# The end of a recurrent kernel: an earlier load of q, more matmuls on zeros, and a last quarter in two

### What is the reference?

```python
xn = layernorm(x)
# recurrent branch, over time, one state of 1024 a batch
Bx = xn @ W_B.T + b_B
h  = tanh(A * h + Bx[t])          # for every t, A is elementwise
s  = hs @ W_C.T + b_C
# feed-forward branch with binarised weights
z  = gelu(xn @ bw1.T + b1) @ bw2.T + b2
out = x + s * silu(z)
```

### What does the change do?

SyncE's load of q's last half for subtile 31 moves from behind the loop to step `QL_STEP` = 8111, ahead of subtile 30's store at step 8181. TensorE's matmuls on zeros go from 10 to 20; they stand ahead of the waits for q, x and the store of the output buffer, not behind them, and their own wait is for 18 steps before the end instead of 14. The last quarter of the final matmul is cut into two parts of 128 columns, in a bank of its own; the four stores of the last subtile are 256 columns each (before: 512, 256, 256). The adds of the last subtile count on a semaphore of their own.

```diff
+WARM = 20
+WARM_STEPS = 18
+QL_STEP = Q_STEP[NPS - 1] + 16
+LAST_BANK = (0, 7, 4, 6)[_left]
-        FIN = [(256 * n, 256 * (n + 1)) for n in range(4)]
-        fin_ps = [pk[k].ap()[:, 0:256] for k in (5, 1, 2, 3)]
+        FIN = [(0, 256), (256, 512), (512, 768), (768, 896), (896, 1024)]
+        FIN_O = [(0, 256), (256, 512), (512, 768), (768, 1024)]
+        fin_ps = [pk[k].ap()[:, 0:c1 - c0] for k, (c0, c1) in zip((5, 1, 2, 3, LAST_BANK), FIN)]
...
+                if t == QL_STEP:
+                    for e in range(2):
+                        sync.wait_ge(s_qst[e], 8 * NPS)
+                    sync.dma_start(out=qi[1][:, 512:1024], in_=q_d[128 * (NJ - 1):128 * NJ, 512:1024]
+                                   ).then_inc(s_qi[3], 16)
...
-            for e in range(2):
-                sync.wait_ge(s_qst[e], 8 * NPS)
-            sync.dma_start(out=qi[1][:, 512:1024], in_=q_d[128 * j:128 * (j + 1), 512:1024]).then_inc(s_qi[3], 16)
-            for n, (c0, c1) in enumerate(((0, 512), (512, 768), (768, 1024))):
-                sync.wait_ge(s_o, 2 * j + c1 // 256)
+            for n, (c0, c1) in enumerate(FIN_O):
+                sync.wait_ge(s_fo, n + 1 if n < 3 else 5)
...
-            for n in range(5):
-                if n < 4:
+            for n in range(6):
+                if n < 5:
...
+            tensor.wait_ge(s_u[0], c_u(T - WARM_STEPS))
+            for k in range(WARM):
+                tensor.matmul(out=warm_ps, lhsT=zero[:, 0:128], rhs=zero, start=(k == 0), stop=(k == WARM - 1))
             for f in range(2):
                 tensor.wait_ge(s_qi[2 * (j % 2) + f], 16 * (j // 2 + 1))
             tensor.wait_ge(s_xo[j % 2], 16 * (j // 2 + 1))
             tensor.wait_ge(s_y[j % 2], 16 * (j // 2))
-            tensor.wait_ge(s_u[0], c_u(T - 14))
-            for k in range(10):
-                tensor.matmul(out=warm_ps, lhsT=zero[:, 0:128], rhs=zero, start=(k == 0), stop=(k == 9))
+            tensor.wait_ge(s_ex, c_ex(j))
```

More of the change, by code:

```diff
@@ L317 @@
 Y_AT = {OUT_STEP[_j, 15] + 6: _j for _j in range(NJ - 1)}
+Y_AT_LAST = OUT_STEP[NJ - 2, 15] + 6
 Q_AT = {t: h for h, t in Q_STEP.items()}
+QL_STEP = Q_STEP[NPS - 1] + 16
+assert QL_STEP < Y_AT_LAST and OUT_STEP[NJ - 3, 15] < QL_STEP < T - 16
+LAST_BANK = (0, 7, 4, 6)[_left]
 SIGN_AT = {t: n for n, t in SIGN_STEP.items()}
@@ L552, in build_nc @@
         s_ex, s_wcm, s_r, s_o = sm("s_ex"), sm("s_wcm"), sm("s_r"), sm("s_o")
+        s_fo = sm("s_fo")
         s_y = [sm(f"s_y{i}") for i in range(2)]
@@ L670, in _ @@
             sync.wait_ge(s_y[0], 16 * (NJ // 2 + 2))
-            sync.wait_ge(s_y[1], 16 * (NJ // 2))
+            sync.wait_ge(s_y[1], 16 * (NJ // 2 + 1))
         @blk.gpsimd
@@ L1051, in _ @@
                 take_h(w, t0, cnt, bk, p, False)
-            for n in range(5):
-                if n < 4:
+            for n in range(6):
+                if n < 5:
                     i = vector.scalar_tensor_tensor(
-                        out=fin_ps[n], in0=fin_ps[n], scalar=0.5, in1=qi[j % 2][:, 256 * n:256 * (n + 1)],
+                        out=fin_ps[n], in0=fin_ps[n], scalar=0.5, in1=qi[j % 2][:, FIN[n][0]:FIN[n][1]],
                         op0=ALU.mult, op1=ALU.mult)
@@ L1060, in _ @@
                 if n >= 1:
-                    cs = slice(256 * (n - 1), 256 * n)
+                    cs = slice(FIN[n - 1][0], FIN[n - 1][1])
                     i = vector.tensor_tensor(out=yo[j % 2][:, cs], in0=fin_ps[n - 1], in1=xo[j % 2][:, cs], op=ALU.add)
                     i._wait_ge(s_r, 16 * j + n)
-                    i.then_inc(s_o, 1)
+                    i.then_inc(s_fo, 1)
         @blk.scalar
```

### Where does the old version spend its time?

One profiled execution on the slowest core, in us unless ns is written; L12 is line 12 of the kernel. 1 busy time (PEld: TensorE's weight loads), 2 busy tenths in 40 slices (PEclk: granted clock), 3 DMA queues, 4 the chain that ended last, 5 costly groups with the idle time before them and its releaser, 6 DMA issues.

```text
span 3333.1 us, 99044 instructions; the slowest of 8 cores (3322.7 to 3333.1 us)
## 1 busy us (share of the span) xinstructions
PE 2237.6 (67%) x13033; PEld 1377.9 (41%) x13033; DVE 3087.7 (93%) x32627; ACT 3040.7 (91%) x32878; POOL 1200.3 (36%) x1660
## 2 busy tenths in 40 slices
PE   5667745666666667777667777777777767677642
PEld 3444423444444444444444444444444444444421
DVE  7888899999999999999999999999999999999987
ACT  6999989999999999999988888888888888888876
POOL 5655645766665666566301111101111011011110
PEclk7766555777777876777878878878888888887775
DMA  5555423454444444444445454444444445444421
GB/s 169 175 158 172 134 66 81 130 148 143 131 135 146 137 138 136 138 151 144 136 123 160 134 156 134 154 145 142 150 155 137 153 138 161 135 139 145 128 87 48
DMA packets 229272, 457.42 MB, mean 137 GB/s; under 512 B 23542, under 2 KB 56566, under 8 KB 224511
## 3 DMA queue, kind: packets, MB, share of 16 engines
q1 hardware_dynamic: 227244, 448.96, 44.1%
q0 software_dynamic: 1216, 2.11, 0.4%
q10 hardware_dynamic: 150, 0.02, 0.0%
HBM read 394.35 MB, written 58.74 MB: 136 GB/s over the span
## 4 chain that ended last, share of the span: by engine, by line
DVE 57%; ACT 38%; PE 3%; issue 2%; DMA 0%; POOL 0%; DVEq 0%; ACTq 0%; POOLq 0%
DVE pk L981 23%; ACT pk L1109 22%; DVE pk L993 20%; DVE pk L1005 7%; ACT pk L1094 5%; ACT stage L1115 3%; ACT d L1141 3%; ACT thb L1164 2%; ACT h_odd L1158 2%; DVE zb L923 2%; DVE raw L912 2%; ACT raw L1158 1%; DVE hsT L904 1%; ACT stage L1158 1%; DVE xsT L891 1%
## 5 line engine op out<-in xcount | busy, mean ns | idle before, releaser
L993 DVE TENSOR_TENSOR_SCAN pk<-pk,d 128x6 f32<-128x6 f32 (+1 forms) x15456 | 1624.3, 166 | 202.7 <-ACT pk L1109 2.7
L1109 ACT ACTIVATE pk<-pk 128x3 f32<-128x3 f32 (+1 forms) x15453 | 1520.3, 157 | 232.9 <-DVE pk L993 8.8
L1311 PE MATMUL pk<-xfT,w1r 128*128 128x256 bf16 x4096 | 671.9, 319 | 751.3 <-ACT h_odd L1158 376.7
L981 DVE TENSOR_TENSOR_SCAN pk<-pk,d 128x4 f32<-128x4 f32 x12160 | 1147.6, 163 | 16.7 <-ACT pk L1089 0.4
L1094 ACT ACTIVATE pk<-pk 128x2 f32<-128x2 f32 x12156 | 1104.9, 157 | 31.2 <-DVE pk L981 1.7
L1311 PEld LDWEIGHTS pk<-xfT,w1r 128*128 128x128 bf16 x4096 | 429.4, 111 | 942.2 <-issue 847.3
L1005 DVE TENSOR_TENSOR pk<-pk,al 128x64 f32<-128x64 f32 (+2 forms) x2512 | 519.5, 207 | 1.2 <-PE pk L1318 1.2
L837 POOL TENSOR_SCALAR thb<-thb 128x512 f32<-128x512 f32 x64 | 95.5, 1492 | 962.5 <-ACT thb L1164 962.5
L845 POOL TENSOR_TENSOR raw<-raw 128x512 f32<-128x512 f32 x62 | 78.3, 1262 | 766.6 <-DVE raw L912 766.6
L1277 PE MATMUL pk<-xsT,wb_sb 128*128 128x256 bf16 x1984 | 346.8, 334 | 0.0
L1344 PE MATMUL pk<-w2r,h_odd 128*128 128x256 bf16 x2048 | 306.2, 303 | 9.4 <-DMA w2r<-s_d 9.3
(11 more groups left out here) (118 smaller groups left out, 2610.0 us busy)
## 6 DMA issues: line engine op xcount, KB each, us to landing
w1r<-s_d SPq DMA_DIRECT2D x512, 256.0 KB, 3.0
w2r<-s_d SPq DMA_DIRECT2D x512, 256.0 KB, 3.4
raw<-w SPq DMA_DIRECT2D x32, 1024.0 KB, 6.6
xq<-xp SPq DMA_DIRECT2D x32, 512.0 KB, 5.1
s_d<-stage SPq DMA_DIRECT2D x64, 256.0 KB, 3.5
xq<-xm SPq DMA_DIRECT2D x32, 512.0 KB, 4.7
q_d<-qb SPq DMA_DIRECT2D x64, 256.0 KB, 3.5
raw<-xm SPq DMA_DIRECT2D x32, 512.0 KB, 4.5
```

Source lines behind the costliest of these rows:

```text
L981: i = vector.tensor_tensor_scan(out=um_ps(v, t % 8), data0=hm_ps(v, t % 8), data1=d1s[:, sl, 2 * c0:2 * (c0 + n)], initial=0.0, op0=ALU.mu ...
L993: i = vector.tensor_tensor_scan(out=u_ps(w, bk, t % 8), data0=h_in, data1=d1s[:, sl, 2 * c0:2 * (c0 + n)], initial=0.0, op0=ALU.mult, op1= ...
L1109: i = scalar.activation(out=h_out, in_=pairs(u_ps(w, bk, t % 8)), func=AF.Tanh)
L1311: i = tensor.matmul(out=f1_ps[g % 2], lhsT=w1r[g % 3][:, 128 * dc:128 * (dc + 1)], rhs=xfT[i_ % 2][:, 256 * dc:256 * (dc + 1)], start=(dc ...
```

### How fast was the old version?

| | |
|---|---|
| timed runs, us | 3334.03, 3350.19, 3351.91 (median 3350.19) |
| profiled execution, span of its slowest core (5), us | 3333.1 |
| spans of the eight cores in it, us | 3322.7 to 3333.1 |
| busy: VectorE, ScalarE, TensorE matmul, GpSimd | 93%, 91%, 67%, 36% |
| chain that ended last: VectorE, ScalarE, TensorE | 57%, 38%, 3% |
| one step of the recurrence at the end (22.27 us of ScalarE for 166 tanh, three a step) | 0.40 us |
| last step's tanh ends | 3322.13 us |
| first copy of the rest of h starts | 3322.03 us |
| TensorE's last matmul ends | 3329.70 us |
| granted clock of TensorE, 3312 to 3325 us | 0.50 |

### What was expected?

The prediction took the VectorE-ScalarE recurrence, left alone, to bound the kernel. An earlier final start (3.4 us) and narrower parts (some 0.3 us, less weight loads) summed to 3.0 to 3.9 us less: 3346 us, within 3329 to 3352 us.

### Faster or slower?

Run time stayed within half a per cent, down by 0.13%.

The changed kernel takes 3344.88 us (median of 21 runs, 3342.06 to 3350.39) against 3350.18 us (21 runs, 3334.03 to 3353.25): ratio 0.9987, 95% interval 0.9981 to 0.9993, so 2.3 to 6.4 us less of 3350. It is faster, and by less than 0.5%.

What follows compares the result with a forecast made beforehand.

Steps and rivals of the forecast that it cites:

- the change acts on the last 20 us only: End of the program: the change leaves the VectorE-ScalarE recurrence alone and gives 3.0 to 3.9 us less, 0.1% of the time.
- The forecast of 3346 us: Whole kernel: 3346 us expected, within 3329 to 3352 us; chance 0.84 of staying within 0.5%.
- the final matmuls' earlier start: TensorE at the end: final matmuls start at about 3322.6 us instead of 3326.03 us, 3.4 us saved.
- their 6.6 us: TensorE's twenty zeros: about ten at 0.44 us, the other ten at half, 4.4 + 2.2 us, ending at 3322.2 us.
- rising in the last of the ten zeros: TensorE before the change: the clock rises only in the last of the ten matmuls on zeros.
- the narrower parts: VectorE's last multiply and add: two narrower parts shorten them by some 0.3 us together.
- eight more weight loads: TensorE's final matmuls: eight more weight loads take back part or all of the 0.3 us.
- the second ten zeros: TensorE before the final matmuls: ten more zeros at half of 0.44 us, 2.2 us, ending just when h arrives.
- the clock stayed low through all twenty: TensorE's zeros, strongest way to end slower: zeros end at 3324.5 us, the program 2.2 us later than before, 3352.4 us.
- where the median falls depends more on the spread than on the change: Timed runs: those before spread over 18 us, five times the gain, so the spread decides the median more.

### Why was the prediction right?

The measured cause: in the kernel before, TensorE's matmuls on zeros stood behind the wait for q's last half, so they began about when the recurrence ended and held the final matmuls until 4.04 us after the last copies of h (median of eight cores). With the change it is 1.18 us, and the program ends 3.1 us sooner after h is complete. Putting twenty zeros ahead of the waits, with the load left late, gave an end of 8.66 us instead of 11.11; loading q early, with the ten zeros left behind the waits, gave 7.76 us on the median core, but 9.1 to 9.7 us on three of eight; the whole change 7.98 and, repeated on another chip, 8.39 us. Either part alone takes all or most of the zeros off the path, so the two don't add.

- That the change acts on the last 20 us only and can give 3.0 to 3.9 us. Right: 3.1 us by the traces, 2.3 to 6.4 us by the times, 2.7 us by the medians of the repeat. The medians of the first comparison lie 5.3 us apart, and no run shows what more than the end is in them. The forecast of 3346 us stands beside 3344.88 us.
- That about 3.4 us come from the final matmuls' earlier start. Right in mechanism, with the size 0.5 us too large: the start moved by 2.9 us. Two terms were off. The zeros were expected as soon as the last multiply of subtile 30 was done, 6.4 us before the copies, and began 5.8 us before them: 0.58 us pass between that multiply's end (3328.32 us in the profile) and the first of them (3328.90 us). And their 6.6 us were taken as a constant, where the cores show 6.04 to 7.21 us, since the clock rises at different times. (It was read as rising in the last of the ten zeros of the kernel before. It rose just behind them: they ended at 3325.48 us, and a granted clock of 0.70 from 3325 to 3326 us puts one rise from 0.50 to 1.00 at 3325.6 us.) So they end 0.26 to 1.42 us after the copies begin, not 0.2 us. With no zeros in the way the final matmuls start at 0.40 us: on the median core the twenty cost 0.8 us of start.
- That the narrower parts shorten the end by some 0.3 us, partly or wholly given back to eight more weight loads. Right in its range: the split alone took 0.08 us off the way to the last add (4.79 to 4.71 us). The loads cost next to nothing, 3.69 us for 40 matmuls against 3.67 us for 32; another 0.2 us went from the stretch behind the last add (2.31 to 2.1 us), by the narrower add, the smaller stores or both.
- That the second ten zeros only fill the time until h comes, at the doubled clock. Too kind to ten. Ten zeros left the final matmuls at the low clock, at least in part, on none of eight cores in the kernel before, one with the split alone, three with the load alone and six in the full change (4.97 to 5.47 us instead of 3.67), and twenty on none of 24 (eight in each of three profiles). On the whole they are worth little all the same: an end of 7.98 and 8.39 us with twenty, 8.74 us with ten, 9.07 us with none. The Trainium skill, TensorE: Matmul & The Clock Gate, section "What's actually happening", states that the state at rest is the throttled one and activity releases it, at a point that varies by 0.5 us either way since it isn't tied to the kernel's start. The traces agree that it varies, but by more: twenty zeros took 6.03 to 7.41 us on 24 cores, with the rise 3.2 to 6.0 us after the first of them.
- That the time would be 2.2 us longer if the clock stayed low through all twenty. That did not happen on any of these 24 cores.
- That where the median falls depends more on the spread than on the change. For one run this was so (18 us of spread in the three times given), but one of those three was out of line: the other 20 of the 21 runs of the kernel before lie within 5.7 us, and 21 runs to a side put the difference outside its own uncertainty.

The advice of the Trainium skill, DMA: Bandwidth & Descriptors, section "Rules for kernel authors", to issue a transfer early and wait for it late, was carried out here in both halves. The runs add that either half was nearly enough: with the early issue alone the final matmuls started 0.4 us after the copies on all eight cores, and waiting late alone (zeros ahead of the wait) hid the load on seven cores of eight and left a wait of 0.50 us on the eighth.

Left open: how many zeros are best. Twenty cost 0.8 us of start on the median core, and with ten in the full change six cores of eight had the low clock for part of the final matmuls; a number between was not run, nor were ten zeros ahead of the waits with the load left late.

### What carries over to other kernels?

Work that has no input of its own, such as matmuls that only raise a clock, belongs ahead of the waits in its engine's program; behind them its own length (here ten matmuls, 3.7 to 4.4 us) is added after a transfer that would otherwise be hidden. When two edits take the same thing off the path, test each alone before adding up what they give. And compare a short end by the time from its last common event, on every core: 3 us of 3350 showed plainly there, in one profile for each kernel, where the times needed 21 runs.

### What did the runs show of the hardware?

- The time from TensorE's first matmul after a rest to the rise of its clock from 1.2 to 2.4 GHz isn't fixed. In the kernel before, the ten zeros of one core took 3.66 us, so it had risen before their end, and with the load alone one core worked for 9.4 us, with short pauses, before it rose; 8.6 us with the split alone.
- The clock can be lost in a short rest: with ten zeros in the full change it stood at 1.00 while TensorE idled for 1.80 us and at 0.50 within a microsecond of its going on. So it went on all four cores of that run with a risen clock and rests of 1.74 to 1.91 us; the seven cores with a risen clock and rests of 0.45 to 1.07 us, in that run and with the load alone, kept it.
- TensorE started on the final matmuls 0.40 to 0.41 us after the first copy of h began, on all 24 cores of the three kernels where nothing else held it. That copy took 0.26 us, so some 0.15 us pass between its end and the matmul.
